# A decoder block on one core: the experts' down projection as three split fp32r products, and a scatter straight into the output

## Chip, cores, metric

One core of one Trainium2 chip runs the whole kernel. The metric is the device time of one execution in microseconds (us), the median of three runs. Engines are TensorE (PE; its weight loads are PEld), VectorE (DVE), ScalarE (ACT), GpSimd (POOL) and SyncE (SP), which here issues DMAs only. A semaphore is counted up by one engine's instruction or by a DMA that has landed (16 per DMA), and another engine waits for it.

## The reference

The input x is 8 x 256 tokens of 512 values. Three residual layers follow:

```python
x = x + attention(layernorm(x))                    # 16 heads of 32, causal, with a bias by distance
x = x + mixer(ctx_2048, ctx_2048, layernorm(x))    # 32 heads of 8 x 8 pairs, long causal convolution
x = x + experts(layernorm(x))                      # 8 experts, top 2 of a router's softmax
# experts:
out = zeros_like(xf)
for e in range(8):
    y = silu(xf @ w1[e].T) * (xf @ w3[e].T) @ w2[e].T    # 512 -> 352 -> 512
    out = out + cw[:, e:e + 1] * y                       # cw: 0 for all but two experts of a token
```

All of it is fp32.

## The kernel before

Tokens lie in 16 tiles of 128 rows. The program is written by hand, one instruction stream for each engine, in stages:

**Attention** (0 to about 415 us). Its projections run as three products in fp32r, a format for TensorE to which fp32 is rounded: a number is split into hi (the rounded value, made by a ScalarE copy) and lo (the number less hi, made by VectorE), and a product is hi x hi + lo x hi + hi x lo (`three_pass`, line 1178).

**Mixer** (about 422 to 627 us). For each of 32 heads GpSimd makes the products kv (`products`, L524), TensorE convolves (`convolve`, L1340) with a Toeplitz strip that SP has loaded (`load_strip`, L377, a ring of four), ScalarE widens the queries (`widen`, L707 and L708), and VectorE multiplies and reduces (`contract`, L967 to L977). SP asks for the strip of head h once the convolution of head h - 4 is done (`y_full` at h - 3). Beside this, the experts' up and gate weights are split once for all tiles: per expert and matrix SP loads the raw weights (`load_raw`, L387), ScalarE rounds (`high_parts`, L715), GpSimd subtracts (`low_parts`, L532), and SP stores both parts in `split_weights` in HBM (`store_split`, L393). Everything SP issues is in one program order, so one wait holds back what stands behind it. One round of this loop is four heads and one expert.

**Third layer norm and router** (about 627 to 690). For each tile SP stores h3 (the normalised rows) and x2 (the sum so far, in `sum_rows`) to HBM (L425, L426), and between them loads expert 0's weights in five pieces. Then VectorE picks two experts for each token and builds tables: a slot for each pair of token and expert, slots grouped by expert and padded to whole tiles. There are 39 slot tiles at most, and always 39 are run. Matrix products with one-hot matrices give each slot its token (L1412) and its gate (L1419). `idx` is the row that a slot reads, `dest` the row to which it adds; an empty slot of partition p adds to row 2048 + p of `sum_rows`, behind the real ones.

**Experts** (about 704 to 990). For slot tile j: GpSimd gathers 128 rows of h3 (`gather`, L577); TensorE transposes them (`rows_T`, L1434), ScalarE makes xgTh (L753) and VectorE xgTl (L1131); TensorE does the up product and the gate product, each in three split parts (`up`, L1441); ScalarE applies silu (L760), VectorE multiplies (L1148); TensorE transposes the hidden rows (`hidden_T`, L1452), VectorE copies them to guT (`rows_gu_T`, L1138 and L1140); TensorE does the **down** product in fp32 (L1461); ScalarE scales by the gate into yo, a ring of four (`rows_out`, L766); and GpSimd adds yo to `sum_rows` with an indirect, accumulating DMA (`scatter`, L590), each after the one before it has landed. TensorE's order shows what covers what:

```python
up(r, e, 0, 1, up_full)                      # up product of tile j
hidden_T(j - 1, ...)
up(r, e, 1, 2, gate_full)                    # gate product of tile j
rows_T(j + 1, ...)
down(j - 1, ...)
```

The weights of four experts fit in SBUF (`whl`, `wd`); SP loads expert e once the first tile behind expert e - 4 is through (`load_expert`). `w_down` is loaded as it comes, in fp32. At the end SP waits for all scatters and copies `sum_rows` to the output in four DMAs, 4 MB from HBM to HBM (L442).

## Time and profile before

| | |
|---|---|
| median of three runs | 1013.92 us (1012.62 to 1014.06) |
| the profiled execution | 1013.98 us |
| its span, first to last instruction | 1012.2 us |
| TensorE busy | 886.8 us, 88% |
| VectorE busy | 617.1 us, 61% |
| ScalarE / GpSimd busy | 325.0 us / 306.3 us |
| down products, L1461 | 107.1 us busy, 234 records for 39 x 3 products |

The profile is of one execution. Busy time is the share of an engine's time in instructions; "idle before" is the gap ahead of an instruction, with what ended it. A matmul's record is longer than the distance to the next, as they overlap, so costs are taken from the chain that ended last, in which pieces follow each other. An fp32 product of 512 columns shows as two records. Names such as `ps<-wd,guT` are output and inputs. The clock of TensorE is given as a fraction of its full 2.4 GHz.

### The profile page before, as it was taken

What the parts mean: (1) busy time and instruction counts of PE and PEld (TensorE: products, weight loads), DVE (VectorE), ACT (ScalarE), POOL (GpSimd) and SP (SyncE); (2) the same over time, 40 slices, a digit from 0 to 9 for tenths busy, and PEclk for the clock granted to TensorE, in tenths of its full rate; (3) what the DMA queues carried; (4) which work ended last, traced back from release to release, by engine and by line L of the source; (5) the groups of instructions that cost most, each with busy time, mean ns of one, the idle gap of its engine ahead of it and who ended that gap; (6) DMA issues with size and microseconds to landing.
All of it is one profiled execution on the core that took longest, in us unless ns stands there. A gap on an engine that the chain in (4) does not pass through costs nothing.

```text
span 1012.2 us, 16736 instructions
## 1 busy us (share of the span) xinstructions
PE 886.8 (88%) x5125; PEld 683.9 (68%) x5126; DVE 617.1 (61%) x1845; ACT 325.0 (32%) x912; POOL 306.3 (30%) x346
## 2 busy tenths in 40 slices
PE   3989998999999987699998895957999999999991
PEld 3877777777777865466655563647787878787870
DVE  6676877687785866399999999965222222222220
ACT  3463645454454554011111221310222222222220
POOL 4100100000100000466666652213345444544421
PEclk9998999899898986799999997975999999999996
DMA  9000000000000060255665652988266676534326
GB/s 343 7 2 1 2 1 3 0 0 0 0 2 1 2 250 1 99 201 200 243 216 212 212 202 118 321 304 337 52 165 183 162 218 173 118 72 74 62 41 186
DMA packets 34194, 121.14 MB, mean 120 GB/s; under 512 B 4256, under 2 KB 4256, under 8 KB 33440
## 3 DMA queue, kind: packets, MB, share of 16 engines
q1 hardware_dynamic: 25408, 100.07, 27.2%
q0 software_dynamic: 8736, 20.45, 10.5%
q8 instruction: 25, 0.41, 0.2%
q14 instruction: 25, 0.20, 0.1%
HBM read 78.75 MB, written 45.96 MB: 123 GB/s over the span
## 4 chain that ended last, share of the span: by engine, by line
PE 56%; DVE 30%; issue 8%; ACT 2%; POOL 1%; DMA 1%; DVEq 1%; POOLq 0%; ACTq 0%
PE ps L1178 15%; PE ps L1441 15%; PE ps L1461 10%; DVE QX L977 7%; DVE terms L967 5%; DVE terms L969 5%; PE ps L1235 4%; PE ps L1248 3%; PE ps L1434 2%; DVE terms L971 2%; DVE sc L855 2%; PE ps L1188 1%; PE ps L1452 1%; PE ps L1262 1%; ACT sc L658 1%
## 5 line engine op out<-in xcount | busy, mean ns | idle before, releaser
L1340 PE MATMUL ps<-kv,strip 128*128 128x320 f32 x640 | 180.8, 439 | 15.7 <-DVE terms L971 15.0
L1441 PE MATMUL ps<-whl,xgTh 128*128 x624 | 169.6, 354 | 3.2 <-DVE xgTl L1131 1.6
L1340 PEld LDWEIGHTS ps<-kv,strip 128*128 128x128 f32 x640 | 120.4, 192 | 76.1 <-issue 24.8
L1441 PEld LDWEIGHTS ps<-whl,xgTh 128*128 128x128 f32 x624 | 109.0, 191 | 21.6 <-issue 21.6
L658 ACT ACTIVATE sc<-sc,nm 128x128 f32<-128x128 f32 (+1 forms) x256 | 112.8, 445 | 22.5 <-DVE nm L843 22.2
L1461 PE MATMUL ps<-wd,guT 128*128 (+1 forms) x234 | 107.1, 593 | 0.8 <-DVE guT L1140 0.8
L1441 PE MATMUL ps<-whl,xgTl 128*128 x312 | 101.3, 325 | 0.0
L1138 DVE COPY guT<-ps 128x256 f32<-128x256 f32 x39 | 16.6, 425 | 135.7 <-PE ps L1452 135.7
L465 POOL TENSOR_TENSOR rs<-ve,mhalf 128x2 f32<-128x2 f32 x16 | 11.4, 712 | 267.1 <-DVE ve L806 267.1
L1235 PE MATMUL ps<-kT,qT 32*128 32x128 f32 (+1 forms) x512 | 70.6, 366 | 15.5 <-DVE mx L839 15.5
L524 POOL TENSOR_TENSOR kv<-cx 128x1280 f32 (+1 forms) x32 | 74.3, 2333 | 23.2 <-PE ps L1340 22.7
L1178 PE MATMUL ps<-hTh,whi 128*128 128x256 f32 x256 | 74.2, 290 | 0.0
L977 DVE TENSOR_REDUCE QX<-terms 128x2048 f32 x32 | 73.1, 2286 | 0.8
L1178 PE MATMUL ps<-hTl,whi 128*128 128x256 f32 x256 | 72.4, 283 | 0.0
L1178 PE MATMUL ps<-hTh,wlo 128*128 128x256 f32 x256 | 72.4, 283 | 0.0
L836 DVE CUSTOM_DVE_ANT_0 sc<-ps,bias_tab 128x128 f32<-128x128 f32 x128 | 36.7, 286 | 53.6 <-issue 53.1
L1248 PE MATMUL ps<-ident,sc 128*128 128x128 f32 x384 | 58.1, 290 | 12.2 <-DVE pT L860 12.2
L855 DVE TENSOR_SCALAR sc<-sc,rsum 128x128 f32<-128x128 f32 (+1 forms) x256 | 67.2, 326 | 2.3
L532 POOL TENSOR_TENSOR xlo<-xraw,xhi 128x1408 fp32r<-128x1408 f32 x16 | 50.9, 3183 | 55.7 <-ACT xhi L715 55.7
L1461 PEld LDWEIGHTS ps<-wd,guT 128*128 128x128 f32 (+1 forms) x234 | 41.6, 191 | 38.3 <-issue 38.3
L590 POOL DMA_INDIRECT sum_rows<-yo,dcol x39 | 62.0, 1590 | 16.1 <-issue 15.2
L1248 PEld LDWEIGHTS ps<-ident,sc 128*128 128x128 f32 x384 | 43.2, 146 | 31.7 <-issue 11.9
(172 smaller groups left out, 1657.4 us busy)
## 6 DMA issues: line engine op xcount, KB each, us to landing
whl<-split_weights SPq DMA_DIRECT2D x32, 704.0 KB, 5.8
split_weights<-xhi SPq DMA_DIRECT2D x16, 704.0 KB, 3.2
split_weights<-xlo SPq DMA_DIRECT2D x16, 704.0 KB, 5.2
strip<-kern_rows SPq DMA_DIRECT2D x32, 256.0 KB, 4.6
cx<-ctx_rev SPq DMA_DIRECT2D x1, 6144.0 KB, 18.1
wd<-w_down SPq DMA_DIRECT2D x8, 768.0 KB, 11.2
xraw<-w_up SPq DMA_DIRECT2D x8, 704.0 KB, 4.2
xraw<-w_gate SPq DMA_DIRECT2D x8, 704.0 KB, 4.1
```

Of the source, the lines that this page charges most:

```text
L524: pool.tensor_tensor(kv[:, r, :, :].rearrange("p n (i d) -> p n i d", d=DIAGS), c[:, :, 0:MD].unsqueeze(3).to_broadcast([P, EC * B, MD, DI ...
L532: pool.tensor_tensor(xlo[:, m, :], xraw[:, m, :], xhi[:, m, :].bitcast(F32), ALU.subtract).then_inc(xlo_ready[m], 1)
L590: pool.indirect_dma_start(out=sum_d[:, :], out_offset=bass.IndirectOffsetOnAxis(ap=dcol[:, r:r + 1], axis=0), in_=yo[:, r, :], in_offset=N ...
L658: ins = act_e.activation(s_t, s_t, ACT.Exp, bias=nm[:, h, t:t + 1], accum_out=sums[:, h, t:t + 1])
L855: ins = dve.tensor_scalar(p_t, p_t, rsum[:, h, t:t + 1], None, ALU.mult)
L977: dve.tensor_reduce(mixer_rows(h), spots(0, [[MD, MD], [1, MD]]), AX.X, ALU.add).then_inc(mixed, 1)
L1178: mm = pe.matmul(dst, lhs, rhs, start=(c == 0 and i == 0), stop=(c == n - 1 and i == 2))
L1235: mm = pe.matmul(ps[:, SB[h % 2], P * t:P + 2 * P * t], qT[par][rows, g, P * t:P * t + P], kT[par][rows, g, 0:P + P * t], start=True, stop ...
L1248: mm = pe.transpose(ps[:, PB[h % 2], P * i:P * i + P], sc[:, h % NE, P * i:P * i + P], ident[:, :])
L1340: mm = pe.matmul(convolved(r)[:, B * lo:B * lo + B, 0:PAIRS], strip[:, r, P * (lo - m):P * (lo - m) + P], kv[:, r, B * m:B * m + B, :], st ...
L1441: mm = pe.matmul(ps[:, bank_w, 0:F], rows[:, r % 2, c, :], whl[:, bass.ds(e, 1), m, part, F * c:F * c + F].squeeze(1), start=(c == 0 and i ...
L1461: mm = pe.matmul(ps[:, 4 + r % 2, :], guT[0:k, r % 2, c, :], wd[0:k, bass.ds(e, 1), c, :].squeeze(1), start=(c == 0), stop=(c == FC - 1))
```

## The change

Two parts.

**Down projection in three split products.** `w_down` is split like the other two matrices: per expert, in the mixer's loop, SP loads it (`draw`), ScalarE rounds it (`dhi`), GpSimd subtracts (`dlo`, written over `draw`), SP stores both in `split_down`. In the expert stage the hidden rows are split too: ScalarE makes guTh after the silu (`hidden_hi`), VectorE guTl (`hidden_lo`) in place of its two copies, and `down` becomes nine fp32r products of 512 columns instead of three in fp32. `wd` doubles to 48 KB per partition and now lies over h3 and the router's tables, so the down pieces of expert 2 wait for the gates (`tables_read`). An expert is six pieces instead of five.

**Scatter into the output.** x2 of tiles 1 to 15 is stored in the output itself, x2 of tile 0 in a tensor of its own, and the scatter adds to the output. Empty slots and all slots of tokens 0-127 add to rows 0-127 of the output, which are overwritten at the end. For those rows ScalarE stores each yo tile in `slot_rows` in HBM (`keep`, one 256 KB DMA per slot tile, issued by ScalarE); after the last scatter GpSimd gathers each token's two rows, VectorE adds them to x2 (`x2_first`), and SP stores 128 rows. The copy of 4 MB is gone. VectorE's table of `dest` takes more steps, and `idx` one fewer.

```diff
+        draw = at("draw", [P, FC * E], 182)
+        dlo = at("dlo", [P, FC * E], 182, F32R)
+        dhi = at("dhi", [P, FC * E], 188, F32R)
         NW = 4
-        PIECES = 5
+        PIECES = 6
         whl = at("whl", [P, NW, 2, 2, EC * F], 64, F32R)
-        wd = at("wd", [P, NW, FC, E], 152)
+        wd = at("wd", [P, NW, 2, FC, E], 152, F32R)
...
-        guT = at("guT", [P, 2, FC, P], 22)
-        yo = at("yo", [P, 4, E], 25)
+        guTh = at("guTh", [P, 2, FC, P], 22, F32R)
+        guTl = at("guTl", [P, 2, FC, P], 25, F32R)
+        yo = at("yo", [P, 4, E], 28)
...
+        dsplit_d = nc.dram_tensor("split_down", [P, NX, 2, FC * E], F32, kind="Internal").ap()
...
-        sum_d = nc.dram_tensor("sum_rows", [B * S + P, E], F32, kind="Internal").ap()
+        y_d = nc.dram_tensor("slot_rows", [SLOT_TILES * P, E], F32, kind="Internal").ap()
+        x2_first_d = nc.dram_tensor("x2_first_rows", [P, E], F32, kind="Internal").ap()
...
+            def load_down(e):
+                if not (isinstance(e, int) and e == 0):
+                    sp.wait_ge(dsplit_stored, 32 * e)
+                sp.dma_start(draw[:, :].unsqueeze(1), w_down[:, bass.ds(e, 1), :, :]
+                             .rearrange("p e c f -> p e (c f)")).then_inc(draw_in, 16)
+            def store_down(e):
+                sp.wait_ge(dlo_ready, e + 1)
+                for i, part in enumerate((dhi, dlo)):
+                    sp.dma_start(dsplit_d[:, bass.ds(e, 1), i, :], part[:, :].bitcast(F32).unsqueeze(1))\
+                        .then_inc(dsplit_stored, 16)
...
+            load_down(0)
             with sp.Fori(1, MH // NS) as i:
                 for r in range(NS):
                     load_strip(NS * i + r, r)
                     (store_split, load_raw)[r % 2](i - (r + 1) % 2, r // 2)
+                store_down(i - 1)
+                load_down(i)
             for m in range(2):
                 store_split(NX - 1, m)
+            store_down(NX - 1)
...
-            def load_expert(e):
+                    sp.dma_start(wd[:, e % NW, n - 4, :, :].rearrange("p c f -> p (c f)").bitcast(F32),
+                                 dsplit_d[:, e, n - 4, :]).then_inc(w_loaded, 16)
+            def load_expert(e, tables_read=False):
                 sp.wait_ge(w_loaded, 16 * PIECES * e)
                 for n in range(PIECES):
+                    if n == 4 and tables_read:
+                        sp.wait_ge(gates_ready, 1)
...
-                sp.dma_start(sum_t[:, t, :], X[:, t, :]).then_inc(x2_stored, 16)
-                if t % 3 == 2:
-                    load_piece(0, t // 3)
+                sp.dma_start(out_t[:, t, :] if t else x2_first_d, X[:, t, :]).then_inc(x2_stored, 16)
+                if t % 2 == 1 and t >= 5:
+                    load_piece(0, (t - 5) // 2)
...
+                load_expert(e, tables_read=(e == 2))
+            sp.wait_ge(gates_ready, 1)
+            sp.dma_start(x2_first[:, :], x2_first_d).then_inc(x2_first_in, 16)
...
-            COPIES = 4
-            for n in range(COPIES):
-                rows = slice(B * S // COPIES * n, B * S // COPIES * (n + 1))
-                sp.dma_start(out_rows[rows, :], sum_d[rows, :]).then_inc(sent, 16)
-            sp.wait_ge(sent, 16 * COPIES)
+            sp.wait_ge(first_sum, TOPK)
+            sp.dma_start(out_t[:, 0, :], x2_first[:, :]).then_inc(sent, 16)
+            sp.wait_ge(x2_stored, 16 * TILES)
+            sp.wait_ge(sent, 16)
...
+            def low_down(e):
+                pool.wait_ge(dhi_ready, e + 1)
+                pool.tensor_tensor(dlo[:, :], draw[:, :], dhi[:, :].bitcast(F32), ALU.subtract).then_inc(dlo_ready, 1)
...
+                    if r == 3:
+                        low_down(i - 1)
             for m in range(2):
                 low_parts(NX - 1, m)
+            low_down(NX - 1)
...
+                    out=out_rows[:, :], out_offset=bass.IndirectOffsetOnAxis(ap=dcol[:, r:r + 1], axis=0),
...
+            for r in range(4):
+                pool.wait_ge(y_stored[r], 16 * ((SLOT_TILES - 1 - r) // 4 + 1))
+            for k in range(TOPK):
+                pool.tensor_copy(gcol[:, k:k + 1], slot[:, k, 0:1]).then_inc(scol_ready, 1)
+            pool.wait_ge(scol_ready, TOPK)
+            carry()
+            for k in range(TOPK):
+                pool.indirect_dma_start(
+                    out=yg[:, k, :], out_offset=None, in_=y_d[:, :],
+                    in_offset=bass.IndirectOffsetOnAxis(ap=gcol[:, k:k + 1], axis=0),
+                ).then_inc(first_in, 16)
...
+            def high_down(e):
+                act_e.wait_ge(draw_in, 16 * e + 16)
+                act_e.activation(dhi[:, :], draw[:, :], ACT.Copy).then_inc(dhi_ready, 1)
...
+            def hidden_hi(j, r, free):
+                act_e.wait_ge(guT_full, j + 1)
+                if free:
+                    act_e.wait_ge(down_full, j - 1)
+                act_e.activation(guTh[:, r % 2, :, :], ps[:, 3, 0:FC * P].rearrange("p (c q) -> p c q", q=P),
+                                 ACT.Copy).then_inc(guT_hi, 1)
             def rows_out(j, r, free):
                 act_e.wait_ge(down_full, j + 1)
                 if free:
                     act_e.wait_ge(added, 16 * (j - 3))
+                    act_e.wait_ge(y_stored[r], 4 * (j - r))
                 act_e.activation(yo[:, r, :], ps[:, 4 + r % 2, :], ACT.Copy,
                                  scale=gslot[:, bass.ds(j, 1)]).then_inc(yo_ready, 1)
+            def keep(j, r):
+                act_e.wait_ge(yo_ready, j + 2)
+                act_e.dma_start(y_t[:, bass.ds(j, 1), :], yo[:, r, :].unsqueeze(1)).then_inc(y_stored[r], 16)
...
             with act_e.Fori(1, ROUNDS) as i:
                 for r in range(4):
                     silu(4 * i + r, r, True)
+                    hidden_hi(4 * i + r - 1, (r - 1) % 4, True)
+                    keep(4 * i + r - 2, (r - 2) % 4)
                     rows_T(4 * i + r + 1, (r + 1) % 4, True)
...
-            dve.tensor_scalar(dummy[:, :], tok[:, 0:1], float(B * S), None, ALU.add)
...
             step(dve.tensor_scalar(padm[:, :], ps[:, 7, 0:SLOT_COLS], 0.0, None, ALU.is_equal))
-            step(dve.scalar_tensor_tensor(out=destf[:, :], in0=padm[:, :], scalar=dummy[:, 0:1],
+            step(dve.scalar_tensor_tensor(out=destf[:, :], in0=padm[:, :], scalar=tok[:, 0:1],
                                           in1=ps[:, 7, 0:SLOT_COLS], op0=ALU.mult, op1=ALU.add))
+            dve.tensor_scalar(idx[:, :], destf[:, :], -1.0, None, ALU.add).then_inc(idx_ready, 1)
+            step(dve.tensor_copy(token[:, :], ps[:, 7, 0:SLOT_COLS]))
+            dve.tensor_scalar(padm[:, :], token[:, :], float(P), None, ALU.is_le)
+            step(dve.scalar_tensor_tensor(out=destf[:, :], in0=token[:, :], scalar=float(P), in1=token[:, :],
+                                          op0=ALU.is_gt, op1=ALU.mult))
+            step(dve.scalar_tensor_tensor(out=destf[:, :], in0=padm[:, :], scalar=tok[:, 0:1], in1=destf[:, :],
+                                          op0=ALU.mult, op1=ALU.add))
             step(dve.tensor_scalar(dest[:, :], destf[:, :], -1.0, None, ALU.add))
-            dve.tensor_single_scalar(idx[:, :], dest[:, :], B * S - 1, ALU.bitwise_and).then_inc(idx_ready, 1)
             step(dve.tensor_tensor(gsplit[:, 1, :, :], gate[:, :, :].rearrange("p t k -> p k t"),
...
-            def rows_gu_T(j, r, free):
-                dve.wait_ge(guT_full, j + 1)
-                if free:
-                    dve.wait_ge(down_full, j - 1)
-                dve.tensor_copy(guT[:, r % 2, 0:FC - 1, :],
-                                ps[:, 3, 0:(FC - 1) * P].rearrange("p (c q) -> p c q", q=P))
-                dve.tensor_copy(guT[0:FLAST, r % 2, FC - 1, :], ps[0:FLAST, 3, (FC - 1) * P:FC * P])\
-                    .then_inc(guT_ready, 1)
+            def hidden_lo(j, r):
+                dve.wait_ge(guT_hi, j + 1)
+                dve.tensor_tensor(guTl[:, r % 2, :, :], ps[:, 3, 0:FC * P].rearrange("p (c q) -> p c q", q=P),
+                                  guTh[:, r % 2, :, :].bitcast(F32), ALU.subtract).then_inc(guT_lo, 1)
...
+            dve.wait_ge(x2_first_in, 16)
+            dve.wait_ge(first_in, 16 * TOPK)
+            for k in range(TOPK):
+                if k:
+                    dve.wait_ge(first_sum, k)
+                dve.tensor_tensor(x2_first[:, :], x2_first[:, :], yg[:, k, :], ALU.add).then_inc(first_sum, 1)
...
-                    mm = pe.matmul(ps[:, 4 + r % 2, :], guT[0:k, r % 2, c, :],
-                                   wd[0:k, bass.ds(e, 1), c, :].squeeze(1), start=(c == 0), stop=(c == FC - 1))
+                    for i, (rows, part) in enumerate(((guTh, 0), (guTl, 0), (guTh, 1))):
+                        mm = pe.matmul(ps[:, 4 + r % 2, :], rows[0:k, r % 2, c, :],
+                                       wd[0:k, bass.ds(e, 1), part, c, :].squeeze(1),
+                                       start=(c == 0 and i == 0), stop=(c == FC - 1 and i == 2))
```

The order of instructions moves at these places. SP, the second half of the mixer's loop body (`split_weights<-xhi` is the store of matrix 1's high part), before:

```order
L393 ISA
L393 DMA split_weights<-xlo 128x1408
L377 ISA
L377 DMA strip<-kern_rows 128x512
L387 DMA xraw<-w_gate 128x1408
L399 REGISTER_ALU
L399 COMPARE_AND_BRANCH
```

and in the changed kernel, to the end of the loop body:

```order
L408 DMA split_weights<-xlo 128x1408
L392 ISA
L392 DMA strip<-kern_rows 128x512
L402 DMA xraw<-w_gate 128x1408
L421 ISA
L421 DMA split_down<-dhi 128x1536
L421 ISA
L421 DMA split_down<-dlo 128x1536
L415 ISA
L415 DMA draw<-w_down 128x1536
L428 REGISTER_ALU
L428 COMPARE_AND_BRANCH
```

Behind the gate weights' load now stand two stores, a register row with the wait for them, and the next draw load, all ahead of the next round's first strip.

ScalarE, one tile in the expert loop (act is the silu, xgTh the next tile's rows, yo the scaled result), before:

```order
L760 ACTIVATE act<-ps 128x352
L750 REGISTER_ALU
L753 ACTIVATE xgTh<-ps 128x512
L765 ISA
L766 ISA
L766 ACTIVATE yo<-ps,gslot 128x512
```

and now:

```order
L822 ACTIVATE act<-ps 128x352
L828 ACTIVATE guTh<-ps 128x384
L841 ISA
L841 DMA slot_rows<-yo 128x512
L812 REGISTER_ALU
L815 ACTIVATE xgTh<-ps 128x512
L834 ISA
L835 REGISTER_ALU
L836 REGISTER_ALU
L836 ACTIVATE yo<-ps,gslot 128x512
```

Between the silu and xgTh the rounding of the hidden rows and the issue of a y store have come in.

GpSimd, the end of its program (dcol and gcol are columns of row numbers, carrier is a one-column operation), before:

```order
L590 DMA sum_rows<-yo,dcol 2176x512
L584 CAST dcol<-dest 128x1
L460 TENSOR_TENSOR carrier<-mhalf 128x1
L590 DMA sum_rows<-yo,dcol 2176x512
L59 UNCONDITIONAL_BRANCH
```

and now:

```order
L628 CAST dcol<-dest 128x1
L496 TENSOR_TENSOR carrier<-mhalf 128x1
L634 DMA out<-yo,dcol 2048x512
L657 CAST gcol<-slot 128x1 x2
L496 TENSOR_TENSOR carrier<-mhalf 128x1
L661 DMA yg<-slot_rows,gcol 128x512 x2
L59 UNCONDITIONAL_BRANCH
```

After the last scatter come two casts and two gathers from `slot_rows`.

## Rows read from the trace of the kernel before

**Rows 1.** Part 4 of the page: shares of the chain that ended last.
```profile
PE 56%; DVE 30%; issue 8%; ACT 2%; POOL 1%; DMA 1%; DVEq 1%; POOLq 0%; ACTq 0%
```

**Rows 2.** Windows of three stages: PE, PEld, DVE, ACT, POOL busy, clock, DMA share, GB/s.
```profile
500.00:524.50 24.50, 22.31 (x80) 14.70 (x79) 23.07 (x21) 5.00 (x10) 15.48 (x6) 1.00 0.61 215
650.00:660.00 10.00, 10.00 (x79) 6.91 (x77) 9.43 (x24) 3.57 (x6) 2.68 (x5) 1.00 0.99 326
850.00:900.00 50.00, 50.00 (x259) 39.67 (x258) 12.84 (x28) 12.07 (x21) 23.64 (x42) 1.00 0.57 146
```

**Rows 3.** The chain, expert stage: start us, us, what.
```profile
717.77 2.58 PE ps L1461 x6
...
907.07 1.93 PE ps L1441 x12
...
976.31 2.58 PE ps L1461 x6
```

**Rows 4.** The chain, attention stage: an output projection.
```profile
138.05 2.73 PE ps L1178 x12
```

**Rows 5.** The instructions of L1178, one form.
```profile
L1178 PE MATMUL ps<-whi,hTh x64: 387/398/797, 17.3 to 325.1; 128*128 128x512 f32 x64
```

**Rows 6.** Timeline of one expert tile: start us, us, engine, line, what, [idle before].
```profile
858.77 0.46 ACT L760 ACTIVATE act<-ps 128x352 f32<-128x352 f32 x1 [1.07 <-PE ps L1441]
...
859.10 0.42 DVE L1138 COPY guT<-ps 128x256 f32<-128x256 f32 x1 [3.51 <-PE ps L1452]
...
860.81 0.60 PE L1434 MATMUL ps<-ident,xg 128*128 128x128 f32 x4
...
861.24 2.31 PE L1461 MATMUL ps<-wd,guT 128*128 x5
861.45 0.60 ACT L753 ACTIVATE xgTh<-ps 128x512 fp32r<-128x512 f32 x1 [2.21 <-PE ps L1434]
...
862.07 0.69 DVE L1131 TENSOR_TENSOR xgTl<-ps,xgTh 128x512 fp32r<-128x512 f32 x1 [0.48 <-ACT xgTh L753]
```

**Rows 7.** Timeline of SP in the mixer.
```profile
512.98 0.36 SPq L393 DMA_DIRECT2D split_weights<-xhi  x1
...
518.43 0.35 SPq L387 DMA_DIRECT2D xraw<-w_up  x1
...
520.66 0.36 SPq L393 DMA_DIRECT2D split_weights<-xhi  x1
...
526.85 0.35 SPq L387 DMA_DIRECT2D xraw<-w_gate  x1
```

**Rows 8.** Timeline of the end.
```profile
987.12 1.56 POOL L590 DMA_INDIRECT sum_rows<-yo,dcol  x1 [0.44 <-issue]
...
991.87 0.19 POOL L460 TENSOR_TENSOR carrier<-mhalf 128x1 f32<-128x1 f32 x1 [2.98 <-DMA sum_rows<-yo,dcol]
992.50 1.55 POOL L590 DMA_INDIRECT sum_rows<-yo,dcol  x1 [0.44 <-issue]
997.09 2.52 SPq L442 DMA_DIRECT2D out<-sum_rows  x4
```

**Rows 9.** Waits from 704 to 980 us: total us, times, longest.
```profile
POOL carrier L460 <- DMA sum_rows<-yo,dcol: 22.3, 8, 4.0
```

**Rows 10.** Timeline of the routing tables.
```profile
692.59 0.20 DVE L1105 TENSOR_SCALAR padm<-ps 128x40 f32<-128x40 f32 x1 [0.47 <-PE ps L1412]
...
695.26 7.05 PE L1419 MATMUL ps<-hot_g,hot_p 128*128 128x80 f32 x32 [2.71 <-DVE hot_g L1117]
```

**Rows 11.** Part 6 of the page: KB each, median us to landing.
```profile
xg<-h_rows,gcol POOLq DMA_INDIRECT x39, 3.4
```

**Rows 12.** The chain, mixer: heads four apart.
```profile
507.68 2.30 DVE QX L977
...
532.40 2.30 DVE QX L977
```

**Rows 13.** Part 5 of the page: busy us, mean ns, idle before.
```profile
L532 POOL TENSOR_TENSOR xlo<-xraw,xhi 128x1408 fp32r<-128x1408 f32 x16 | 50.9, 3183 | 55.7 <-ACT xhi L715 55.7
```

More of the change, by code:

```diff
@@ L206, in decoder_block @@
         xg = at("xg", [P, NG, E], 0)
+        x2_first = at("x2_first", [P, E], 36)
+        yg = at("yg", [P, TOPK, E], 38)
         xgTh = at("xgTh", [P, 2, EC, P], 8, F32R)
@@ L225, in decoder_block @@
         h3_t = h3_d.rearrange("(t p) e -> p t e", p=P)
-        sum_t = sum_d.rearrange("(t p) e -> p t e", p=P)
+        out_t = out_rows.rearrange("(t p) e -> p t e", p=P)
+        y_t = y_d.rearrange("(j p) e -> p j e", p=P)
         x_in0, x_in1, x_in = sem("x_in0"), sem("x_in1"), sem("x_in")
@@ L266, in decoder_block @@
         w_loaded = sem("w_loaded")
+        draw_in, dhi_ready, dlo_ready = sem("draw_in"), sem("dhi_ready"), sem("dlo_ready")
+        dsplit_stored = sem("dsplit_stored")
         gcol_ready = sem("gcol_ready")
@@ L271, in decoder_block @@
         act_ready, gu_ready = sem("act_ready"), sem("gu_ready")
-        guT_full, guT_ready = sem("guT_full"), sem("guT_ready")
+        guT_full, guT_hi, guT_lo = sem("guT_full"), sem("guT_hi"), sem("guT_lo")
         down_full, yo_ready = sem("down_full"), sem("yo_ready")
         x2_stored, added, sent = sem("x2_stored"), sem("added"), sem("sent")
+        y_stored = [sem(f"y_stored{r}") for r in range(4)]
+        scol_ready, first_in, first_sum = sem("scol_ready"), sem("first_in"), sem("first_sum")
+        x2_first_in = sem("x2_first_in")
         dcol_ready, hot_g_ready = sem("dcol_ready"), sem("hot_g_ready")
@@ L421, in _ @@
                 sp.wait_ge(xsplit_stored[m], 32 * NX)
+            sp.wait_ge(dsplit_stored, 32 * NX)
             sp.wait_ge(mixed, MH)
@@ L590, in scatter @@
                 pool.indirect_dma_start(
-                    out=sum_d[:, :], out_offset=bass.IndirectOffsetOnAxis(ap=dcol[:, r:r + 1], axis=0),
+                    out=out_rows[:, :], out_offset=bass.IndirectOffsetOnAxis(ap=dcol[:, r:r + 1], axis=0),
                     in_=yo[:, r, :], in_offset=None, compute_op=ALU.add,
@@ L722, in widen_4 @@
                         high_parts(i, r - 2)
+                high_down(i)
             widen_4(0, first=True)
@@ L771, in _ @@
                 silu(j, j, j >= 2)
+                if j >= 1:
+                    hidden_hi(j - 1, j - 1, j - 1 >= 2)
+                if j >= 2:
+                    keep(j - 2, j - 2)
                 rows_T(j + 1, (j + 1) % 4, j + 1 >= 2)
@@ L783, in _ @@
                 silu(j, j % 4, True)
+                hidden_hi(j - 1, (j - 1) % 4, True)
+                keep(j - 2, (j - 2) % 4)
                 if j + 1 < SLOT_TILES:
@@ L786, in _ @@
                 rows_out(j - 1, (j - 1) % 4, True)
+                if j == SLOT_TILES - 1:
+                    hidden_hi(j, j % 4, True)
+            keep(SLOT_TILES - 2, (SLOT_TILES - 2) % 4)
             rows_out(SLOT_TILES - 1, (SLOT_TILES - 1) % 4, True)
+            keep(SLOT_TILES - 1, (SLOT_TILES - 1) % 4)
         @block.vector
@@ L1448, in hidden_T @@
                 if free:
[L1449 removed]
+                    pe.wait_ge(guT_lo, j)
                 for c in range(FC):
@@ L1455, in down @@
             def down(j, r, e, free):
-                pe.wait_ge(guT_ready, j + 1)
+                pe.wait_ge(guT_lo, j + 1)
                 if free:
```

15 lines of the change are left out of this document (6 added, 9 removed).

## The prediction

> **What bounds the kernel now.** I read the chain that ended last first: 56% of the span is TensorE and 30% VectorE [rows 1]. Then one window from each stage that the change touches [rows 2]. In the mixer (500 to 524.5 us) VectorE is busy 23.07 of 24.5 us, TensorE 22.31, GpSimd 15.48, and the DMA engines 61% of the time at 215 GB/s. In the third layer norm (650 to 660) the DMA engines are 99% busy. In the expert stage (850 to 900) TensorE is busy throughout, at the granted clock of 1.00, while VectorE and ScalarE work a quarter of the time; so each microsecond off TensorE there is a microsecond off the end, until some other chain becomes longer.
>
> The chain gives the period of an expert tile: the first down product of the loop starts at 717.77 and the one 36 tiles later at 976.31 [rows 3], 258.54/36 = 7.18 us. Of these 2.58 are down(j-1), 1.93 each one product of twelve (up, gate), and the rest seven transposes.
>
> **Down projection.** Before, three chunks of fp32 by 512 columns take 2.58 us. Now there are nine fp32r products of 512 columns. The attention stage does exactly this form: twelve of them make 2.73 us [rows 4, 5], 0.2275 each, so nine take 2.05 us. Gain 0.53 x 39 tiles = 20.7 us. This holds if nothing on the other engines becomes longer than 7.18 - 0.53 = 6.65 us:
> - *guT to down.* Transposes of tile j-1 end as the silu of tile j begins; the copies on VectorE start at 859.10, down at 861.24 [rows 6]. Now ScalarE's guTh waits behind the silu (ends 859.23), takes about 0.50 us (384 columns, between 0.46 for 352 and 0.60 for 512), then guTl on VectorE takes about 0.56 (0.69 for 512 columns of the same form xgTl, scaled). Ready at about 860.4, 0.8 us ahead of down. Cost nothing, because the gate product covers it.
> - *xT to up.* down(j-1) now covers less: xgTh starts at 861.45 and xgTl ends at 862.76; down would end at 861.24 + 2.05 = 863.29 [rows 6]. 0.5 us is left. The y store is issued on ScalarE before xgTh, in the 2 us where ScalarE has only the silu and guTh; SP's issues of such stores show 0.35 us [rows 7].
> - *The scatter chain.* Scatter j waits until scatter j-1 has landed. At the end it is seen bare: issue 987.12, landed 991.87, next issue 992.50, a period of 5.38 us [rows 8]. The 256 KB y store is new beside it; at 352 GB/s (215/0.61) it holds the engines 0.75 us, so 6.1 at worst, below 6.65. "DMAs issued from the SP, ACT and POOL queues all run on the same 16 DMA engines", says the Trainium skill (Trainium Kernel Development and Optimization, Key Constraints); that is why the 0.75 is counted although the queue is another. While weights load, a scatter is late: 8 such waits, 22.3 us in all, the longest 4.0 [rows 9]. The yo ring of four absorbs that, about 20 us of lag, and each later tile wins back at least half a microsecond.
>
> On the last tile the handover is bare: ScalarE and VectorE in series in place of VectorE alone, about +0.5 us. Term: -20.7 + 0.5 = **-20.2**.
>
> **Routing.** Between the index product and the gates product TensorE waits from 692.59 to 695.26 on a chain of small VectorE operations [rows 10]. The four that made dest and idx start 0.1 to 0.3 us apart; now there are eight before the same gsplit. Four more at about 0.2: **+0.8**. The first gather starts a little earlier, but the gates product stands before its transposes, so that buys nothing. Loads of expert 2's down weights and of expert 3 move behind the gates; their first tiles come more than 50 us later.
>
> **End.** Before: from the issue of the last scatter at 992.50 to the span's end 1012.2 are 19.7 us, of which the copy of 4 MB from 997.09 on takes 15.1 [rows 8]. Now: y slots of rows 0-127 are gathered after the last scatter is issued. GpSimd is free 1.2 us after that issue, two casts and the carry take 1.2, the second gather issues 1.0 to 1.5 later and lands in 3.4 [rows 11], two adds of 0.7 with their waits make 1.6, the 256 KB store about 3.4 (as the gather of the same size), the end 0.3: 12.0 in all. The last y store (issued some 2 us before the last scatter) and that scatter itself land sooner than this. Term: 12.0 - 19.7 = **-7.7**, between -5 (every DMA 1 us slower) and -9.5 (store and gather 1 us faster).
>
> **Mixer.** New for each of eight experts: a 768 KB load, two 768 KB stores, a rounding on ScalarE (under 1.5 us) and a subtraction on GpSimd. VectorE, the bound, gets nothing; its round of four heads is 532.40 - 507.68 = 24.7 us [rows 12]. GpSimd's subtraction is 3.18 x 1536/1408 = 3.47 us [rows 13], so 15.5 + 3.5 = 19 of 24.7: it fits. The doubtful part is SP, since store_down and load_down stand ahead of the next strip in its program, and load_down waits for the stores to land. From its rows [rows 7]: first pair issued 512.98, landed 518.43; second pair 520.66, landed 526.85. The first is 1.44 MB in 5.45 us, which at 352 GB/s leaves 1.35 us for the landing itself. The third pair (1.57 MB, behind a 0.72 MB load) then needs 2.29/0.352 + 1.35 = 7.9 us, until 534.8. The next strip is issued at 535.4 instead of 527.7 (0.9 behind the load at 526.85). A strip is due about three heads (18.5 us) after it may be asked for; 9 us remain, and it lands in 4.4 behind the draw load: some 4.7 us slack. The DMA engines have 5.27 + 2.36 = 7.63 MB per round, 21.7 us; with the three landings in which they run dry the round is 24.7 to 25.7 us. Over 7 rounds that loses 0 to 7 us, of which the slack takes 4.7. I take **+1.0**, ends 0 and +3. The last dlo comes after the last xlo: 3.5 us plus the stores, about 627, and the first normalise wants it at about 631.
>
> By the Trainium skill (DMA: Bandwidth & Descriptors, Latency and other measured facts) a DMA has some 2 us of fixed cost, and by its Specifications a core gets about 358 GB/s from HBM; an estimate by these gives a round of 7.63/0.358 + 3 x 2 = 27.3 us, and the mixer would lose 14 us. The trace gives 1.35 for the landing, so I keep the sum, and the case is the first rival below.
>
> **Third layer norm.** The DMA engines are full there [rows 2]: 512 KB per tile and one piece in three tiles. Now one piece in two tiles, from tile 5 on; that backlog grows by about 0.6 to 1 us per piece, and h3's slot is asked for again only four tiles (some 9 us) later. Nothing; up to +2.
>
> **Sum.** -20.2 + 0.8 - 7.7 + 1.0 = -26.1. The profiled execution took 1013.98 us (span 1012.2), 0.06 above the median of the runs; 1013.98 - 26.1 = 987.9, and I say **988** us.
>
> **Rivals.**
> 1. *SP's round in the mixer becomes the bound.* For it: SP waits out three landings in a row per round and the DMA engines would be 88% busy. Against: 1.35 us per landing and strips with slack. Place: TensorE's convolution waiting for its strip. Worked from rows: if each landing costs 2.2 instead of 1.35 in the fuller queue, the round is 21.7 + 6.6 = 28.3 with nothing overlapped; the draw load and the strip run while SP already waits for its next release, some 2 us, so say 26.5. (26.5 - 24.7) x 7 - 4.7 = +8 against a sum with 0 for the mixer, so 995; with nothing overlapped 1007. Chance 0.18, most of it under 1000. The page's estimate above would give 1000.
> 2. *The expert period does not fall.* The new handover over ScalarE is late, or scatters slowed by y stores and weight loads (5.38 + 4.0 = 9.4 in a burst) outlast the yo ring. Then TensorE waits, and half of the gain or all of it goes: +10 to +20, 998 to 1008. Against: 0.5 and 0.8 us of room, and 20 us of ring. Chance 0.06.
> 3. *The end gives nothing*: the chain y store, gather, add, store takes 19.7 us after all: 996. Against: each link's row is short. Chance 0.04.
> 4. *Slower.* The mixer loses more than the other terms give: 27.1 + 4.7 over 7 rounds is 4.5 us per round, a round above 29.2 us. At the 326 GB/s of the 99% busy window [rows 2], 7.63 MB take 23.4 us, and three landings of 2.0 with nothing overlapped make 29.4: that is about the point, and a round of 30 us loses 37.1 - 4.7 = 32.4, so 1013.98 - 27.1 + 32.4 = 1019. It needs a slower rate and longer landings and no overlap, all three. Chance 0.04.
> That the change does not do what it says is no case apart: the attention stage runs the same form of product.
>
> **Numbers.** Forecast (984 to 992) 0.67; rival 1 0.18, 2 0.06, 3 0.04, 4 0.04; within 0.2% 0.01. A measurement of this kernel can tell 0.2%, 2 us, from no change. The range runs from 984 (end at -9.5, mixer at 0, routing at +0.5) to 1000 (rival 1 nearly whole, rival 3). Faster 0.95, same 0.01, slower 0.04.
>
> **What would show it.** Right: down products 2.05 us in the chain, tiles 6.65 apart, TensorE 100% busy in 850 to 900; a VectorE round of 24.7 us in the mixer with TensorE not waiting for strips; 12 us from the last scatter to the end; TensorE idle about 3.5 us ahead of the gates product. Wrong: an idle time of TensorE ended by a strip's DMA; down waiting for guTl, or up for xgTl; yo waiting for added or y_stored; a normalise waiting for the down stores; more than 15 us after the last scatter.

## The result, and the profile after

The changed kernel takes **1004.92 us** (median of four runs, 1002.40 to 1005.72) against 1013.99 for the kernel before on the same chip: ratio 0.9905, 95% interval 0.9881 to 0.9930. It is faster, by 9 us, where the prediction had 26 and a range that ended at 1000. The profiled execution took 1002.4 us with a span of 1000.7, 11.5 less than before. It was the fastest of the four, 2.5 us under their median, so the sums below, which go by its trace, explain a little less loss than the median shows.

The page of the changed kernel, part 4 (the chain that ended last):

```profile
PE 54%; DMA 18%; DVE 12%; issue 9%; POOL 2%; SPq 2%; ACT 2%; DVEq 0%; POOLq 0%; ACTq 0%
```

DMA was 1% of this chain [rows 1] and is 18% now, at VectorE's expense: for part of the program the end hangs on transfers. The windows (us, then busy us of PE, PEld, DVE, ACT, POOL, then clock, DMA share, GB/s) say where:

```profile
500.00:524.50 24.50, 19.91 (x70) 13.18 (x69) 23.07 (x21) 6.38 (x11) 18.35 (x8) 0.96 0.86 296
549.00:573.50 24.50, 23.48 (x80) 16.10 (x80) 20.89 (x20) 5.80 (x11) 16.55 (x6) 0.93 0.82 290
...
850.00:900.00 50.00, 49.62 (x292) 45.31 (x291) 13.49 (x23) 15.52 (x29) 27.73 (x49) 1.00 0.78 210
```

In 549 to 573.5, VectorE, which sets the mixer's pace, works 20.89 of 24.5 us where it had worked 23.07. In the expert stage TensorE, which had been busy throughout [rows 2], has 0.38 us of holes in 50.

Points of the two traces, the same event in each (us from the start of the span; the later columns are differences):

| event | before | after | late by | added there |
|---|---|---|---|---|
| end of the mixer's last contraction | 627.07 | 632.96 | +5.9 | +5.9 |
| first normalise of the third layer norm | 630.87 | 640.15 | +9.3 | +3.4 |
| gates product | 695.26 | 704.90 | +9.6 | +0.4 |
| up product of tile 1 | 712.93 | 723.26 | +10.3 | +0.7 |
| first down product | 717.77 | 728.13 | +10.4 | 0 |
| down product 36 tiles later | 976.31 | 974.22 | -2.1 | -12.5 |
| last scatter issued | 992.50 | 989.32 | -3.2 | -1.1 |
| end of the span | 1012.2 | 1000.7 | -11.5 | -8.3 |

The mixer lost 9.3 us where 1.0 was in the sum; the 39 tiles gave 13.6 where 20.2 was. The end gave 8.3, and 7.7 had been worked out. The 0.4 in the row of the gates product is two things. The routing itself costs what was forecast: ahead of the gates product TensorE is idle for 3.56 us instead of 2.71 [rows 10], and the third layer norm in front of it was 0.5 us shorter in this execution.

```profile
704.90 7.05 PE L1515 MATMUL ps<-hot_g,hot_p 128*128 128x80 f32 x32 [3.56 <-DVE hot_g L1210]
```

The 0.7 at tile 1 is its own small thing: TensorE's granted clock is still 0.50 (its lower level, 1.2 GHz) in 718 to 720, where the same stretch before (708 to 710) shows a mean of 0.71.

**Mixer.** SP's timeline for one round:

```profile
517.02 0.35 SPq L415 DMA_DIRECT2D draw<-w_down  x1
...
518.46 0.36 SPq L408 DMA_DIRECT2D split_weights<-xhi  x1
...
526.15 0.35 SPq L402 DMA_DIRECT2D xraw<-w_up  x1
...
527.29 0.36 SPq L408 DMA_DIRECT2D split_weights<-xhi  x1
...
535.23 0.35 SPq L402 DMA_DIRECT2D xraw<-w_gate  x1
535.77 0.36 SPq L421 DMA_DIRECT2D split_down<-dhi  x1
...
544.04 0.35 SPq L415 DMA_DIRECT2D draw<-w_down  x1
```

From one draw load to the next are 27.02 us, longer than VectorE's 24.7 [rows 12]. They hold three pairs of stores, each waited for: from the first store of a pair to the load behind its landing are 7.69, 7.94 and 8.27 us. Before, the first two pairs took 5.45 and 6.19 [rows 7]. In the chain they follow each other with nothing between but SP's own issues:

```profile
527.83 7.38 DMA split_weights<-xlo
535.23 0.35 SPq L402
...
536.31 7.59 DMA split_down<-dlo
```

The waits from 430 to 650 us (total us, times, longest) give the place at which it is felt:

```profile
ACT dhi L776 <- DMA draw<-w_down: 37.0, 7, 7.7
PE ps L1436 <- DMA strip<-kern_rows: 11.3, 4, 3.7
DVE h L1081 <- DMA split_down<-dlo: 3.6, 1, 3.6
```

TensorE's convolution waits for its strip four times, the event that the prediction had named as the sign of its first rival. Once more, for 3.5 us until 522.7, it waits for kv (L560), since GpSimd had a late subtraction of weights (L568) in front of it: the same delay by another queue. TensorE did nothing from 520 to 522.5, and the granted clock behind it was 0.50, the lower level (the columns are those of the windows above):

```profile
520.00:522.50 2.50, 0.00 (x0) 0.00 (x0) 2.31 (x2) 1.17 (x1) 2.50 (x2) 0.98 0.97 340
522.50:525.00 2.50, 2.31 (x5) 1.52 (x6) 2.50 (x2) 0.82 (x3) 2.21 (x2) 0.50 1.00 418
```

The convolution behind this wait took 7.0 us instead of 5.4, and those at 549.7 and 576.4, behind waits for strips, 7.2. The one behind the last wait, at 602.9, took 5.5, so in this execution the lower clock added next to nothing to the mixer's end.

The normalise waits for the last down stores. Why these are late stands in the chain: the last draw load waited for the stores before it.

```profile
628.97 1.49 ACT dhi L776
...
630.53 3.45 POOL dlo L574
...
634.76 5.20 DMA split_down<-dlo
...
640.15 0.55 DVE h L1081
```

**Expert stage.** The chain of one tile:

```profile
904.27 0.44 PE ps L1530 x4
904.71 2.10 PE ps L1558 x9
906.80 0.25 issue
907.05 2.18 PE ps L1537 x12
909.23 0.33 PE ps L1548 x3
909.56 1.92 PE ps L1537 x12
```

The nine down products take 2.10 us, nearly as worked out, but behind them TensorE stands 0.25 us, and the up product that follows takes 2.18 instead of 1.92. This is one of the longer holes; on average hole and longer product together cost a tile 0.15 us. Nothing that the profile shows was waited for ("issue"): of the two handovers, guT to down and xT to up, each held TensorE up once in 39 tiles, at the first and at the last. What lies there is in TensorE's own sequencer. Ahead of each up product it reads the tile's expert into a register, reads that expert's place in the ring, computes, and waits on semaphores. The rows of the line with the first read, before (L1467) and after (L1565); the three times are the least, median and greatest ns:

```profile
L1467 PEldq TENSOR_LOAD <-eid x39: 297/303/817, 702.1 to 975.1; - x39
```

```profile
L1565 PEldq TENSOR_LOAD <-eid x39: 296/518/972, 708.8 to 973.9; - x39
```

This read takes 0.52 us at the median instead of 0.30, but the two reads ahead of a tile are not longer together: by the single records they took 0.95 us on average before and 0.86 in the changed kernel. In the kernel before, the slow one was the second, of the place (21 of 78 such reads took over 0.4 us, and 1 of 78 now); in the changed kernel it is the first (22 of 39, and 7 before). What changed is when they run. Before, the first read began 2.7 to 3.3 us ahead of the next up product, now 1.9 to 2.5 us, inside the down products, which are shorter. The sequencer also has twice the register rows for the down products, six a tile instead of three, some 0.12 us apart:

```profile
L1461 PEldq FUSED_REGOPS  x117: 46/46/46, 716.1 to 986.9; - x117
```

```profile
L1558 PEldq FUSED_REGOPS  x234: 46/46/46, 727.0 to 984.9; - x117
```

In the tile shown, the first read starts at 904.78 and takes 0.73 us, the second starts at 905.95, the last semaphore is passed at 906.89, and the up product starts at 907.05. Reads and register steps follow each other all the way.

**End.** The timeline, with ends of idle times:

```profile
989.32 1.55 POOL L634 DMA_INDIRECT out<-yo,dcol  x1 [0.46 <-issue]
...
991.62 1.03 POOL L661 DMA_INDIRECT yg<-slot_rows,gcol  x1 [0.15 <-issue]
992.95 0.99 POOL L661 DMA_INDIRECT yg<-slot_rows,gcol  x1 [0.30 <-issue]
996.67 1.42 DVE L1263 TENSOR_TENSOR x_first<-x_first,yg 128x512 f32<-128x512 f32 x2 [12.44 <-DMA yg<-slot_rows,gcol]
998.18 0.34 SPq L477 DMA_DIRECT2D out<-x_first  x1
```

11.4 us from the issue of the last scatter to the end, where 12.0 was worked out, against 19.7 [rows 8].

### The profile page after: what moved, and what is told of

Read it like the earlier page. It is cut to its first block, busy times and chain, and to the rows that moved or that the text cites. A ratio compares the mean times of both kernels' runs of the same rounds, so it can differ in the third digit from the quotient of the medians.

```text
span 1000.7 us, 17328 instructions
## 1 busy us (share of the span) xinstructions
PE 874.2 (87%) x5242; PEld 707.5 (71%) x5243; DVE 616.8 (62%) x1811; ACT 351.3 (35%) x959; POOL 337.7 (34%) x359
## 4 chain that ended last, share of the span: by engine, by line
PE 54%; DMA 18%; DVE 12%; issue 9%; POOL 2%; SPq 2%; ACT 2%; DVEq 0%; POOLq 0%; ACTq 0%
PE ps L1274 15%; PE ps L1537 15%; DMA split_weights<-xlo 9%; PE ps L1558 8%; DMA split_down<-dlo 6%; PE ps L1331 4%; PE ps L1344 3%; PE ps L1530 2%; DVE sc L941 2%; PE ps L1284 1%; PE ps L1358 1%; PE ps L1548 1%; ACT sc L714 1%; DVE sc L925 1%; DVE hn L897 1%
## 5 line engine op out<-in xcount | busy, mean ns | idle before, releaser
L1436 PE MATMUL ps<-kv,strip 128*128 128x320 f32 x640 | 183.9, 449 | 20.6 <-DMA strip<-kern_rows 11.3
L1436 PEld LDWEIGHTS ps<-kv,strip 128*128 128x128 f32 x640 | 124.8, 197 | 79.6 <-issue 30.5
L1537 PE MATMUL ps<-whl,xgTh 128*128 x624 | 156.9, 334 | 4.2 <-issue 2.2
L1537 PEld LDWEIGHTS ps<-whl,xgTh 128*128 128x128 f32 x624 | 108.2, 191 | 13.9 <-issue 12.4
L1229 DVE TENSOR_TENSOR guTl<-ps,guTh 128x384 fp32r<-128x384 f32 x39 | 21.8, 558 | 143.7 <-ACT guTh L828 143.7
L501 POOL TENSOR_TENSOR rs<-ve,mhalf 128x2 f32<-128x2 f32 x16 | 11.4, 714 | 264.0 <-DVE ve L892 264.0
L1558 PE MATMUL ps<-wd,guTh 128*128 (+1 forms) x234 | 82.9, 409 | 1.5 <-DVE guTl L1229 1.5
L560 POOL TENSOR_TENSOR kv<-cx 128x1280 f32 (+1 forms) x32 | 74.3, 2336 | 18.9 <-PE ps L1436 18.3
L634 POOL DMA_INDIRECT out<-yo,dcol x39 | 62.0, 1589 | 12.0 <-issue 8.9
L1331 PEld LDWEIGHTS ps<-kT,qT 32*128 32x128 f32 x512 | 43.0, 196 | 32.5 <-DVE mx L925 18.9
L568 POOL TENSOR_TENSOR xlo<-xraw,xhi 128x1408 fp32r<-128x1408 f32 x16 | 51.0, 3185 | 41.5 <-ACT xhi L771 41.5
```

The source lines that it names most:

```text
L560: pool.tensor_tensor(kv[:, r, :, :].rearrange("p n (i d) -> p n i d", d=DIAGS), c[:, :, 0:MD].unsqueeze(3).to_broadcast([P, EC * B, MD, DI ...
L568: pool.tensor_tensor(xlo[:, m, :], xraw[:, m, :], xhi[:, m, :].bitcast(F32), ALU.subtract).then_inc(xlo_ready[m], 1)
L634: pool.indirect_dma_start(out=out_rows[:, :], out_offset=bass.IndirectOffsetOnAxis(ap=dcol[:, r:r + 1], axis=0), in_=yo[:, r, :], in_offse ...
L1331: mm = pe.matmul(ps[:, SB[h % 2], P * t:P + 2 * P * t], qT[par][rows, g, P * t:P * t + P], kT[par][rows, g, 0:P + P * t], start=True, stop ...
L1436: mm = pe.matmul(convolved(r)[:, B * lo:B * lo + B, 0:PAIRS], strip[:, r, P * (lo - m):P * (lo - m) + P], kv[:, r, B * m:B * m + B, :], st ...
L1537: mm = pe.matmul(ps[:, bank_w, 0:F], rows[:, r % 2, c, :], whl[:, bass.ds(e, 1), m, part, F * c:F * c + F].squeeze(1), start=(c == 0 and i ...
```

## The experiments

The theory: (A) the mixer loses its 9 us because load_down waits on SP for the stores that it has just issued, with strips queued behind it; (B) the tiles lose 0.15 us each to TensorE's sequencer. The rivals: the DMA engines are simply full in the mixer, and y stores or a late handover slow the tiles. "Rounds" are the distances between contractions four heads apart. In the profiled executions the mixer's first contraction began at different times, 431.4 to 435.8 us, in no order with the edits, so I compare stages, not spans; the ratios come from several runs each. A tile's period was 6.836 us in the changed kernel, and 6.843 and 6.845 in the two runs that leave the expert stage as it is (e3, e8), so 0.08 us a tile is well above its spread.

**Each half alone.** e1_down_only keeps the scatter, tables and end of the kernel before:

```diff
-                    out=out_rows[:, :], out_offset=bass.IndirectOffsetOnAxis(ap=dcol[:, r:r + 1], axis=0),
+                    out=sum_d[:, :], out_offset=bass.IndirectOffsetOnAxis(ap=dcol[:, r:r + 1], axis=0),
...
-                    keep(4 * i + r - 2, (r - 2) % 4)
```

> The down part alone (split products, split_down in the mixer's loop); the end is as before: scatter into sum_rows, copy of 4 MB, no y stores. Theory: the mixer loses some 9 us to SP's round, the tiles gain only 0.35 us each because the sequencer of TensorE reads its registers (two loads, eid and place, at each tile's start) in less time than before; y stores have no part in it. Then about 1010 us, tiles 6.8 to 6.9 us apart. Rival: the y stores and slow scatters hold the tiles up; without them tiles are 6.65 apart and the time is about 1004.

Measured: 1006.73 us, ratio 0.9928 (0.9912 to 0.9944). Rounds up to 27.8 us, strips waited for three times (8.6 us), tiles of 6.75 us, 20.2 us from the last scatter to the end. The time is 3 us better than expected. From the first contraction to the first normalise the mixer is 8.1 us longer than before, so its loss belongs to the down weights. Of the tiles' loss against 6.69, a little under half, 0.06 of 0.15 us, is there without y stores; that they have no part in it was wrong, and e7 takes this up.

e2_scatter_only keeps the fp32 down product and loads its weights as they come:

```diff
-                    sp.dma_start(wd[:, e % NW, n - 4, :, :].rearrange("p c f -> p (c f)").bitcast(F32),
-                                 dsplit_d[:, e, n - 4, :]).then_inc(w_loaded, 16)
+                    sp.dma_start(wd[:, e % NW, :, :], w_down[:, e, :, :]).then_inc(w_loaded, 16)
```

> The scatter part alone: fp32 down product, w_down not split, mixer as before. Theory: +0.8 in the tables, -8.3 at the end, tiles still 7.18 apart: 1006.5 us. Rival (y stores cost the tiles time): tiles above 7.18, time 1008 or more.

Measured: 1007.45 us, ratio 0.9920 (0.9904 to 0.9937). Rounds of 24.7, tiles of 7.18, 11.5 us at the end. That is the end's gain and little else: 1 us above the forecast, with TensorE idle 3.78 us ahead of the gates product instead of 2.71. The y stores cost nothing while down is in fp32.

**The wait taken away (A).** e3_two_draws gives draw and dlo two buffers, so that the load of expert e needs the stores of e - 2 only. The rounded part dhi keeps one buffer, and ScalarE, not SP, now waits for its stores. e3 also writes the loops of SP, GpSimd and ScalarE out, since the buffers alternate:

```diff
-        draw = at("draw", [P, FC * E], 182)
+        draw = at("draw", [P, 2, FC * E], 182)
...
-                if not (isinstance(e, int) and e == 0):
-                    sp.wait_ge(dsplit_stored, 32 * e)
+                if e >= 2:
+                    sp.wait_ge(dsplit_stored, 32 * (e - 1))
...
-            with sp.Fori(1, MH // NS) as i:
+            for i in range(1, MH // NS):
```

> The whole change, with two buffers for the raw down weights, so that SP asks for the next expert's without waiting for the stores of this one to land (loops of SP, ScalarE and GpSimd in the mixer written out for it). Theory: SP's serial round (22.2 us of bytes and three landings of 1.6 us) was the bound; with two landings it is 25.4 us against VectorE's 24.7, the mixer gets back 5 to 7 us: 998 to 1000 us. Rival: the DMA engines' bandwidth is the bound, whatever SP waits for: round stays 27 us, time 1004 to 1005.

Measured: 993.31 us, ratio 0.9785 (0.9772 to 0.9798). This is 5 us better than expected, as the whole loss of the mixer comes back and not 5 to 7 us: the 25.4 us worked out for SP's round were too many. Every round is 24.7 or 24.8 us, no strip is waited for, and the first normalise comes 3.8 us behind the last contraction, as before, instead of 7.2. SP's timeline shows the draw load directly behind the stores:

```profile
527.39 0.42 SPq L421 DMA_DIRECT2D split_down<-dhi  x1
527.86 0.43 SPq L421 DMA_DIRECT2D split_down<-dlo  x1
528.33 1.36 SPq L415 DMA_DIRECT2D draw<-w_down  x1
529.74 1.24 SPq L392 DMA_DIRECT2D strip<-kern_rows  x1
```

and the windows that the DMA engines carry as much as before or more:

```profile
500.00:524.50 24.50, 22.28 (x81) 14.72 (x80) 23.07 (x21) 6.38 (x11) 18.63 (x8) 1.00 0.86 308
549.00:573.50 24.50, 22.27 (x81) 14.71 (x80) 23.07 (x20) 6.38 (x11) 18.61 (x8) 1.00 0.89 316
```

The same bytes go through in 24.7 us at a share of 0.89. The rival of full engines falls: SP's one program order was the bound, by one wait out of three. The tiles are still 6.84 us apart, so this edit touches the mixer's loss alone.

**Control.** e8_unrolled is the changed kernel with the three loops written out and nothing else:

```diff
-            with sp.Fori(1, MH // NS) as i:
+            for i in range(1, MH // NS):
```

> The whole change with only the loops of SP, ScalarE and GpSimd in the mixer written out, as e3 has them, one draw buffer: the control for e3. Theory: no change, 1004 to 1005 us, mixer rounds up to 27 us. Rival: the loop form itself caused part of e3's gain: below 1002.

Measured: 1006.98 us, ratio 0.9923 (0.9903 to 0.9943), rounds up to 28.0 us. None of e3's gain is the loops'; the kernel is if anything slower than expected. It also shows how much the loss varies. From the first contraction to the first normalise the kernel before takes 197.4 us. The five profiled kernels whose SP waits for the down stores that it has just issued take 205.5 (e1), 206.9 (the changed kernel), 207.7 (e4), 208.9 (e7) and 211.3 (e8), and the three with two buffers 197.6 each. So the loss was 8 to 14 us, and that of the table above (9.5 by this measure) is near its low end.

**The register reads taken away (B).** e4_registers computes the expert's place in the ring instead of reading it, and keeps it for the next tile's down, where the loop allows it. So 68 of the 117 reads go: one ahead of every up product, and in most tiles the one ahead of down:

```diff
-                e = ring_place(j)
+                e = pe.snap(expert % NW)
...
-                    down(j - 1, (r - 1) % 4, ring_place(j - 1), not (isinstance(j, int) and j <= 2))
+                    down(j - 1, (r - 1) % 4, ring_place(j - 1) if e_before is None else e_before,
+                         not (isinstance(j, int) and j <= 2))
```

> The whole change, with the ring place computed from the expert's number in a register instead of loaded, and kept for the down product of the next tile (3 of 4 tiles): one register load per tile less at its start. Theory: the sequencer needs 2.0 to 2.5 us from the load of eid to the first up product, and down covers only 2.09; with 0.6 us less the gaps close, tiles 6.69 apart, 36 x 0.15 = 5.4 us: 999.5 us. Rival (TensorE waits there for xgTl or for another engine): no change, 1004 to 1005.

Measured: 998.00 us, ratio 0.9837 (0.9820 to 0.9853). Tiles of 6.689 us instead of 6.84, so 36 of them give 5.4, and the chain has no hole:

```profile
900.93 0.44 PE ps L1530 x4
901.37 2.09 PE ps L1558 x9
903.46 1.92 PE ps L1537 x12
905.38 0.33 PE ps L1548 x3
```

The first read, of the expert, is still there (0.37 us at the median, up to 0.93). TensorE is busy 50.00 of 50 us in 850 to 900, though e8 shows the same there with tiles of 6.845, so the period decides and not this share. The mixer's rounds are as slow as in the changed kernel (up to 27.0 us). The rest of the median's 7 us is within the two intervals.

**The y stores.** e7_no_y_stores has no `keep`, and its last two gathers read other rows, so that rows 0-127 of the output are left without their experts' sums:

```diff
-                    keep(4 * i + r - 2, (r - 2) % 4)
...
-                    out=yg[:, k, :], out_offset=None, in_=y_d[:, :],
+                    out=yg[:, k, :], out_offset=None, in_=h3_d[:, :],
```

> The whole change, but no y store is made and the last two gathers read other rows (h3's, by idx) instead of slot_rows: rows 0-127 of the output lack their experts' sums. Theory: y stores cost the tiles little: e1, which has none, has tiles 6.75 apart against 6.84, so 3 us, 1001 to 1002 us. Rival: they cost nothing in the tiles and e1's difference is noise of the register loads: 1004 to 1005.

Measured: 1003.12 us, ratio 0.9890 (0.9861 to 0.9919), no different from the changed kernel within the intervals. Tiles take 6.757 us instead of 6.84, so the y stores have a part of the loss, 0.08 of 0.15 us; with the register reads gone (e4) the stores cost nothing, the tile being 6.69 with them. So they act through the same spot: the first read took 0.43 to 0.44 us on average in the two kernels without y stores (e7, e1) and 0.55 to 0.57 in the three with them and both reads (the changed kernel, e3, e8). The tiles are as expected, the time is 1 us above it: the mixer was slower still, with rounds up to 29.6 us.

**Both repairs.** e5_both joins e3 and e4.

> Two draw buffers and the register change together. Theory: the two causes lie in different stages and add: 9 us of the mixer and 5 to 7 of the tiles come back, 987 us, which is the time first predicted. If they interact (a later cover is gone), less than the sum of the two single gains: above 989.

Measured: 989.59 us, ratio 0.9743 (0.9725 to 0.9761), rounds of 24.7 and tiles of 6.689. In the trace both losses are gone, each whole in its stage, and neither repair disturbs the other. By the medians the sum is 3 us short: 15.3 us against 11.6 + 6.9, and 989.59 lies above the 989 that the expectation had named as the sign of an interaction. The stages show none; in the profiled execution the first contraction began at 435.4 us instead of 433.2, which the edits do not touch.

e6_both_dest_late also moves the five operations that make dest behind the products hot_g, that is, behind what the gates product waits for:

```diff
-            step(dve.tensor_copy(token[:, :], ps[:, 7, 0:SLOT_COLS]))
...
-            step(dve.tensor_scalar(dest[:, :], destf[:, :], -1.0, None, ALU.add))
             step(dve.tensor_tensor(gsplit[:, 1, :, :], gate[:, :, :].rearrange("p t k -> p k t"),
...
+            step(dve.tensor_copy(token[:, :], ps[:, 7, 0:SLOT_COLS]))
...
+            step(dve.tensor_scalar(dest[:, :], destf[:, :], -1.0, None, ALU.add))
```

> As e5, with the five operations that make dest moved behind the hot_g products, so that they run while TensorE does the gates product. Theory: TensorE's idle time ahead of the gates product falls by 0.8 to 1.0 us, 986 us. Rival: the index chain is hidden by the scheduler of the gathers, no change against e5.

Measured: **986.61 us**, ratio 0.9722 (0.9707 to 0.9736), the fastest of all: 28 us below the kernel before, where the change alone gave 9. Its median and e5's differ by 3.0 us with intervals that overlap; the trace puts 1.1 of it down to the edit (TensorE is idle 2.49 us ahead of the gates product against 3.57 in e5, and 2.71 before). The rival, no change, falls. That is a little above the expected 0.8 to 1.0 us.

## Why the prediction was right or wrong

**Down products: right.** 2.09 us against 2.05 worked out, 0.04 too little; over 39 tiles that is 1.6 us.

**"This holds if nothing on the other engines becomes longer": here the first step failed.** The three chains that I checked stayed out of the way, as worked out: guTl and xgTl each held TensorE up once only, and the ring never held yo up. The scatters did fall behind: GpSimd waited for one 21 times, and they were issued up to 11.2 us after their yo, where it had been 3.0 before. But in every tile of the loop yo started 0.26 to 0.29 us behind its down product. (The page of waits puts 13 waits of yo down to a scatter's DMA; by these records that is the event nearest in time, and not what was waited for.) What I left out was the engine itself. The chain of register reads in TensorE's sequencer had been hidden by 2.58 us of down. With 2.09 us it no longer was, and three more register rows a tile had joined the chain. The y stores, put at nothing as well, cost 0.08 of the 0.15 us a tile (e7); without them the chain's first read was shorter. e4 shows the size: 6.84 to 6.689, and 6.689 is what the pieces give (2.09 + 1.92 + 0.33 + 1.92 + 0.44 = 6.70). That is 5.4 us over 36 tiles; with the 1.6 of the down products it is 7.0, near the missing 6.6.

**Mixer: the second step that failed**, at +9.3 against +1.0 and an upper end of +3. Two parts. SP's round: I had 24.7 to 25.7 us, and it was 27.02. The timeline had been worked out for the third pair alone (7.9 us, measured 8.27), with the first two left as they were; but what the third pair delays, the draw load and a strip, now travels beside the first, and the next ones beside the second, and these took 2.2 and 1.8 us more. The bytes were nearly right, 7.63 MB (7.73 by the sizes in part 6 of the page); at the rate of the window (296 GB/s at a share of 0.86, so 344) they take 22.2 us, where I had 21.7, and the remaining 4.8 over three landings is 1.6 each, where I had 1.35. A round that is 2.3 us too long every time eats any slack and then shows. The first strip of a round was asked for 9.3 us later than before at head 8, where 7.7 had been worked out, 14.9 later at head 16 and 20.9 at head 28; the growth between, 11.6 us in five rounds, is the round's. The contractions first lost time at head 16, and 5.8 us in all. So they covered some 15 us of lateness, where the prediction had 7.7 + 4.7 = 12.4: the slack was larger than worked out, and the round is the term that was mis-sized. The Trainium skill (DMA: Bandwidth & Descriptors, Latency and other measured facts) gives some 2 us of fixed cost, by which the estimate in the prediction was a round of 27.3 us; the trace agrees with the round, at 27.02, though its landing was 1.6 us and the mixer lost 9.3 instead of 14. The other part, 3.4 us, is the last stores. I had them landed "about 627"; that came from a draw load on time, but SP's lag had moved the last one, and they landed at 639.96.

**Rival 1 happened**, in its own place (TensorE waiting for strips) and near its size, +8 against +9.3. **Rival 2 happened in part**, 6.6 us where it had 10 to 20, but through neither of the two mechanisms that it named. In the prediction's cases each of the two stood alone; that both could happen had no case, and together they make up the difference.

**Routing: right.** TensorE's idle time ahead of the gates product grew by 0.85 us, and +0.8 had been worked out. **End: right**, -8.3 against -7.7; e2 has it by itself. **Third layer norm: right**, nothing: without the routing it was 0.5 us shorter than before. Both together are the +0.4 of the table.

**The sum**: 988 + 8.3 (mixer) + 6.6 (tiles) + 0.7 (clock at tile 0) - 0.4 (layer norm and routing) - 0.6 (end) = 1002.6, and 1002.4 was the profiled execution.

**What stays open.** Why a register read takes 0.30 us at one time and up to 0.97 at another is not known. It does not take an fp32r down product: of the 117 reads 28 took over 0.4 us in the kernel before and 29 in e2, both with down in fp32, and 23 in the changed kernel. All 28 of the kernel before, and 21 of these 23, began in the 1.25 us ahead of the end of the transposes of the next tile's rows, or within 0.2 us behind it. With shorter down products the tile's first read lies there, and before it was the second. What in that stretch slows a read, and how the y stores add to it, was not tried. Nor was it tried which of the two reads that e4 takes away closes the hole.

## What to carry to other kernels

A store, a wait for its landing and the next load in one queue make every round longer, here 27.0 us instead of 24.7, and everything behind them in that queue pays; a second buffer of 6 KB per partition removed the wait and gave 9 us by the trace, 12 by the medians. When an engine's cover shrinks, check its own sequencer as well as the other engines: register reads and waits between the last instruction and the next do not shrink with the product that covered them. Two rivals that do not exclude each other want a case in which both happen.

## What the runs showed of the hardware that was not expected

- A register read by TensorE's sequencer took 0.30 us at least and up to 0.97. The slow ones, 28 of 117 before and 23 now, nearly all began around the end of the transposes. From a tile's first read to its first product were 1.9 to 2.5 us in the changed kernel. An up product behind a hole of 0.07 to 0.25 us took 2.18 or 2.19 us as well, instead of 1.92.
- A DMA queue with three store-and-wait pairs per round took 27.0 us for some 7.7 MB at a DMA share of 0.86, and with one of the waits gone 24.7 us at 0.89 and 316 GB/s.
- y stores of 256 KB, of which ScalarE issues one per tile, cost TensorE 0.08 us a tile, but only while the sequencer's chain was bare: with e4's reads taken away the tile was 6.689 us with them.
- Behind a wait in the mixer (no product from 520 to 522.5 us) TensorE's granted clock was 0.50 until 525, and the convolution took 7.0 us instead of 5.4.
